# Expert rows in tiles of 128, four a round, and routing's zero rows by one indexed DMA

### Which function is being tuned?

```python
def _L0_ffn_ref(hidden_states, gate_w, w1, w3, w2, e_bias):
    E, K, H, I = 32, 4, 128, 96
    x = hidden_states.reshape(-1, H)                    # 4096 rows
    scores = sigmoid(x @ gate_w.T)
    _, topk_ids = top_k(scores + e_bias[None, :], K)
    topk_w = take_along_axis(scores, topk_ids, axis=1)
    topk_w = topk_w / sum(topk_w, axis=1, keepdims=True)
    combine = zeros((T, E)).at[arange(T)[:, None], topk_ids].add(topk_w)
    g = einsum('th,ehi->tei', x, w1)
    u = einsum('th,ehi->tei', x, w3)
    a = silu(g) * u * combine[:, :, None]
    return einsum('tei,eih->th', a, w2)
...
x = x + _L0_xattn_ref(_layernorm(x), ctx_1024, ctx_1024, ...)
x = x + _L0_ffn_ref(_layernorm(x), ...)
x = x + _L1_xattn_ref(_layernorm(x), ctx_1024, ctx_1024, mask, mask, mask, ...)
x = x + _L1_ffn_ref(_layernorm(x), ...)
```

### Which lines change?

Tiles have 128 rows instead of 256, and a round has four of them, so a round still has 512 rows. The static number of tiles is 16384/128 + 32 = 160 in place of 16384/256 + 32 = 96, hence 40 rounds in place of 48. Each upper product becomes four groups of three matmuls of 128 columns instead of two of 256. The 32 zero stores with register addresses become one indirect DMA from GpSimd among the last group's scatters: each of 128 partitions writes 32 zero rows (16 KB) at an address from `pad_at`; its source, `blank`, is filled by ScalarE after group 6, so the split of w2 moves one group ahead. The packing of `slot` into `chosen["row"]` moves from routing's close into seven steps in the rounds. The first row loads are issued ahead of the weights of the last part, not behind them.

```diff
-TILE = 256
+TILE = 128
...
-PAIRS = TILES // 2
+QUADS = TILES // 4
+WINDOW = 32
...
-        def zero_pads(engine, first):
-            engine.wait_ge(s_listed, 1)
-            bases = [engine.alloc_register(f"pad{first}_{n}") for n in range(4)]
-            for e in range(4 * first, E0, 8):
-                engine.reg_load(bases, pad_row[0:1, e:e + 4])
-                for base in bases:
-                    at = engine.snap(base, min_val=0, max_val=E0 * STRIDE - TILE)
-                    engine.dma_start(half_rows(rows_x[bass.ds(at, TILE), :]), zeros[:, :, :]).then_inc(s_zero, 16)
...
+                    if g == G - 1:                                        # tensor, after ranks(g)
+                        pe.wait_ge(s_sum, 2 * G)
+                        for quarter in range(4):
+                            last = nc.tensor.matmul(PAD_COUNT[E0 * quarter:E0 * quarter + E0, :], so_far[:, G, :], ones16[:, 0:1],
+                                                    start=True, stop=True, tile_position=(0, E0 * quarter))
+                        last.then_inc(s_pad, 1)
...
-                    if g == 5:                                            # scalar, end of group g
+                    if g == 4:
                         split(5, parts[5])
+                    if g == 6:
+                        act.wait_ge(s_parted, 6)
+                        nc.scalar.activation(blank.rearrange("p (n c) -> p n c", c=4 * D),
+                                             zeros[:, :, :].rearrange("p j c -> p (j c)").unsqueeze(1).broadcast_to(
+                                                 [P, WINDOW // 2, 4 * D]), ACT.Copy).then_inc(s_blank, 1)
...
-                zero_pads(act, 1)
...
+                    if g == G - 1:                                        # vector, after choose(g)
+                        dve.wait_ge(s_pad, 1)
+                        nc.vector.tensor_tensor(pad_at[:, :], PAD, PAD_COUNT, ALU.add).then_inc(s_pad, 1)
...
-                    if g == 6:
+                    if g == 5:
                         split(5, parts[5])
...
                     for t in range(GB):                                   # gpsimd, group g
+                        if g == G - 1 and t == 1:
+                            pool.wait_ge(s_pad, 2)
+                            pool.wait_ge(s_blank, 1)
+                            nc.gpsimd.indirect_dma_start(rows_x, bass.IndirectOffsetOnAxis(ap=pad_at[:, 0:1], axis=0),
+                                                         blank, None).then_inc(s_padded, 16)
...
-                sp.wait_ge(s_zero, 16 * (E0 + 1))                         # sync, second block
+                sp.wait_ge(s_zero, 16)
+                sp.wait_ge(s_padded, 16)
+                sp.wait_ge(s_scatter[0], 256 * (G // 2))
+                sp.wait_ge(s_scatter[1], 256 * (G // 2))
+                bases = [sp.alloc_register(f"rows{i}") for i in range(8)]
+                def load(q):
+                    if q % 2 == 0:
+                        sp.reg_load(bases, base_x[0:1, 4 * q:4 * q + 8])
+                    if q >= 4:
+                        sp.wait_ge(s_turn, q - 3)
+                    for i in range(4):
+                        at = sp.snap(bases[q % 2 * 4 + i], min_val=0, max_val=E0 * STRIDE)
+                        sp.dma_start(listed[:, q % 4, i, :], rows_x[bass.ds(at, TILE), :]).then_inc(s_listed[q % 4], 16)
+                for q in range(4):
+                    load(q)
...
                 def up(q):
-                    mine = bases[q % 3 * 2:q % 3 * 2 + 2]
-                    pe.reg_load(mine, base_w[0:1, 2 * q:2 * q + 2])
-                    for i in range(2):
+                    mine = bases[q % 3 * 4:q % 3 * 4 + 4]
+                    pe.reg_load(mine, base_w[0:1, 4 * q:4 * q + 4])
+                    for i in range(4):
                         at[q, i] = pe.snap(mine[i], min_val=0, max_val=(E0 - 1) * REC)
...
-                        for i in range(2):
+                        for i in range(4):
                             o = bank[q % 2][0:I0, i * TILE:(i + 1) * TILE]
...
+                def pack(step):                                           # vector, second block
+                    if step:
+                        dve.wait_ge(s_packed, step)
+                    if step == 0:
+                        last_ = nc.vector.tensor_tensor(packed[:, :, :], slot[:, :, :],
+                                                        shift[:, :].unsqueeze(1).broadcast_to([P, B, E0]), ALU.add)
...
+                    if q % 2 == 1 and 5 <= q < 5 + 2 * 7:
+                        pack(q // 2 - 2)
```

More of the change, by code:

```diff
@@ L1038, in sem @@
         return mem.enter_context(nc.semaphore(f"{name}_x0"))
-    def half_rows(listed_rows):
-        return listed_rows.rearrange("(j p) c -> p j c", p=P)
     record = sb("record", [P, E0, REC], F16)
@@ L1046, in experts0 @@
     ident16 = sb("ident16", [P, P], F16)
+    slot, shift = sb("slot", [P, B, E0]), sb("shift", [P, E0])
     base_x, base_w = sb("base_x", [1, TILES], I32), sb("base_w", [1, TILES], I32)
-    s_scatter, s_zero, s_late = [sem("scatter0"), sem("scatter1")], sem("zero"), sem("late")
+    s_scatter, s_zero, s_padded, s_late = [sem("scatter0"), sem("scatter1")], sem("zero"), sem("padded"), sem("late")
     with ExitStack() as routing:
@@ L1059, in experts0 @@
         raw2 = raw_even[0:I0, :].rearrange("p (e d) -> p e d", d=D)
-        table = rt("table", [P, 256 + 2 * TILES])
-        EBASE, STEP, COUNT, FIRST_ROW = table[:, 192:224], table[0:E0, 224:256], table[0:E0, 256:256 + TILES], table[0:1, 256 + TILES:]
+        table = rt("table", [P, 256 + 2 * TILES + 1])
+        EBASE, STEP, COUNT, FIRST_ROW = table[:, 192:224], table[0:E0, 224:256], table[0:E0, 256:256 + TILES], table[0:1, 256 + TILES:256 + 2 * TILES]
+        PAD = table[:, 256 + 2 * TILES:]
         half = rt("half", [P, 192], F16)
@@ L1075, in experts0 @@
         group_sum, so_far = rt("group_sum", [P, E0]), rt("so_far", [P, G + 1, E0], F16)
-        placed, slot = rt("placed", [P, GB, E0]), rt("slot", [P, B, E0])
+        placed = rt("placed", [P, GB, E0])
         slots, index = rt("slots", [P, GB, 8]), rt("index", [P, B, K0], U32)
         same = rt("same", [P, GB, K0, E0])
-        pad_row = rt("pad_row", [1, E0], I32)
         count_col, longer, tiles_col = rt("count_col", [E0, 1]), rt("longer", [E0, E0]), rt("tiles_col", [E0, 1])
@@ L1082, in experts0 @@
         row_a, row_b = rt("row_a", [1, TILES]), rt("row_b", [1, TILES])
-        shift = rt("shift", [P, E0])
-        packed, packed8 = raw3[:, :, 0:E0], raw3[:, :, E0:E0 + 8]
+        pad_at = rt("pad_at", [P, 1], U32)
         s_table, s_raw = rsem("table"), [rsem(f"raw{n}") for n in range(6)]
@@ L1091, in experts0 @@
         s_split, s_c, s_counted, s_listed = (rsem(n) for n in ("split", "choice", "counted", "listed"))
+        s_pad, s_blank = rsem("pad"), rsem("blank")
         XT = [psum[:, n, :].bitcast(F16) for n in range(2)]
         LG, RK = ([psum[:, n, 0:GB * E0], psum[:, n, 256:256 + GB * E0]] for n in (2, 3))
-        CNT, ROW = psum[:, 4, 0:128], psum[:, 4, 128:512]
+        CNT, ROW, PAD_COUNT = psum[:, 4, 0:128], psum[:, 4, 128:508], psum[:, 4, 508:509]
+        blank = raw_even[:, :].bitcast(F16)
         KV = [psum[:, 5 + n, :] for n in range(3)]
@@ L1143, in _ @@
                         store_keys(g, n)
+                    if g == 0:
+                        sp.wait_ge(s_set, 4)
+                        sp.dma_start(rows_x[E0 * STRIDE:E0 * STRIDE + TILE, :], zeros[:, 0, :]).then_inc(s_zero, 16)
                     if g == 3:
@@ L1149, in _ @@
                                      a["L1_xattn_Wo"].rearrange("(c p) h -> p c h", p=P)).then_inc(s_late, 16)
-                sp.wait_ge(s_set, 4)
-                sp.dma_start(half_rows(rows_x[E0 * STRIDE:E0 * STRIDE + TILE, :]), zeros[:, :, :]).then_inc(s_zero, 16)
-                zero_pads(sp, 0)
                 for n in range(2):
@@ L1234, in _ @@
                     keep(g, 13, 17)
[L1235 to L1238, removed]
+                pe.wait_ge(s_pad, 2)
+                nc.tensor.matmul(CNT[0:E0, 0:1], so_far[:, G, :], ones16[:, 0:1], start=True, stop=True).then_inc(s_counted, 1)
+                pe.wait_ge(s_listed, 1)
                 nc.tensor.matmul(CNT[0:E0, 64:65], UP_TO, tiles16[:, 0:1], start=True, stop=True)
                 nc.tensor.matmul(CNT[:, 96:96 + E0], tiles16[:, :], BELOW, start=True, stop=True).then_inc(s_counted, 1)
-                pe.wait_ge(s_listed, 3)
+                pe.wait_ge(s_listed, 2)
                 nc.tensor.matmul(ROW[0:1, 0:TILES], ones16[0:E0, 0:1], passed[:, :], start=True, stop=True)
-                nc.tensor.matmul(ROW[0:1, 256:256 + TILES], tiles16[:, 0:1], passed[:, :], start=True,
+                nc.tensor.matmul(ROW[0:1, TILES:2 * TILES], tiles16[:, 0:1], passed[:, :], start=True,
                                  stop=True).then_inc(s_counted, 1)
@@ L1446, in _ @@
```

(69 more changed lines are left out.)

### Where does the old version spend its time?

One profiled execution on the slowest core, in us unless ns is written; L12 is line 12 of the kernel. 1 busy time (PEld: TensorE's weight loads), 2 busy tenths in 40 slices (PEclk: granted clock), 3 DMA queues, 4 the chain that ended last, 5 costly groups with the idle time before them and its releaser, 6 DMA issues. The chain is left out here.

```text
span 1210.4 us, 27323 instructions
## 1 busy us (share of the span) xinstructions
PE 919.7 (76%) x10334; PEld 697.6 (58%) x10334; DVE 722.5 (60%) x1774; ACT 568.0 (47%) x930; POOL 614.5 (51%) x582
## 2 busy tenths in 40 slices
PE   3479988865676654399980378988889899998998
PEld 1357766542232221399980157877778777886565
DVE  3567776626677557255544465667676676564665
ACT  1157777746565563166660133333333333333554
POOL 1258898764777767144446744444362631112454
PEclk9998999957778877599995678989898998999999
DMA  5221122008548757777758102241413223000001
GB/s 166 78 67 55 64 78 76 2 13 282 217 180 273 281 190 273 201 201 202 202 158 332 40 25 91 93 127 55 161 51 131 93 83 132 12 2 1 19 18 36
DMA packets 112064, 144.03 MB, mean 119 GB/s; under 512 B 14325, under 2 KB 93090, under 8 KB 105794
## 3 DMA queue, kind: packets, MB, share of 16 engines
q1 hardware_dynamic: 74050, 110.81, 27.1%
q0 software_dynamic: 8192, 16.79, 4.5%
q10 hardware_dynamic: 29696, 14.68, 4.2%
HBM read 76.60 MB, written 65.40 MB: 117 GB/s over the span
## 5 line engine op out<-in xcount | busy, mean ns | idle before, releaser
L940 POOL DMA_INDIRECT fetched_a<-rows_y,chosen_row x128 | 122.7, 959 | 173.5 <-DVE att_a L833 121.0
L1497 POOL DMA_INDIRECT rows_x<-rows_r,index_r x128 | 137.8, 1077 | 66.3 <-issue 36.7
L450 POOL TENSOR_TENSOR p_lo_a<-probs_a,p_hi_a 128x1024 f16<-128x1024 f32 x64 | 136.0, 2129 | 46.7 <-ACT p_hi_a L313 46.6
L640 PEld LDWEIGHTS psum<-v_x_a,probs_a 128*128 128x128 f32 x1024 | 127.7, 201 | 3.2
L640 PE MATMUL psum<-v_x_a,probs_a 128*128 128x65 f32 x1024 | 128.8, 282 | 0.0
L1675 POOL TENSOR_TENSOR h_lo_t<-hidden_t,h_hi_t 96x512 f16<-96x512 f32 x48 | 55.4, 1154 | 92.3 <-ACT h_hi_t L1643 92.3
L818 DVE TENSOR_REDUCE negmax_a<-psum 128x8 f32<-128x1024 f32 x64 | 78.1, 1221 | 19.3 <-PE psum L625 10.0
L312 ACT ACTIVATE probs_a<-psum 128x1024 f32<-128x1024 f32 x64 | 65.7, 1026 | 34.5 <-PE psum L170 34.4
L359 DVE TENSOR_REDUCE negmax_a<-psum 128x8 f32<-128x1024 f32 x64 | 77.8, 1215 | 4.6 <-PE psum L186 4.4
L691 PE MATMUL psum<-wo,att_t_a 128*128 128x128 f32 x512 | 63.9, 278 | 8.2 <-ACT att_t_a L752 5.8
L691 PEld LDWEIGHTS psum<-wo,att_t_a 128*128 128x128 f32 x512 | 60.7, 192 | 15.8 <-DVE comb_t L808 4.7
(11 more groups left out here) (366 smaller groups left out, 2967.6 us busy)
## 6 DMA issues: line engine op xcount, KB each, us to landing
values<-v_out_r SPq DMA_DIRECT2D x16, 1040.0 KB
v_x_a<-values SPq DMA_DIRECT2D x16, 1040.0 KB
keys<-k_out_r SPq DMA_DIRECT2D x16, 1024.0 KB
listed_t<-rows_x SPq DMA_DIRECT2D x96, 128.0 KB, 2.4
rows_y<-result_t ACTq DMA_DIRECT2D x48, 256.0 KB, 2.4
k_a_a<-keys SPq DMA_DIRECT2D x16, 512.0 KB
k_b_a<-keys SPq DMA_DIRECT2D x16, 512.0 KB
q_pad_a<-narrow_q SPq DMA_DIRECT2D x64, 64.0 KB
```

The costliest lines, as they stand in the source:

```text
L450: nc.gpsimd.tensor_tensor(p_lo[:, s % RING0, :], probs[:, s % NPR, :], p_hi[:, s % RING0, :], ALU.subtract).then_inc(s_plo, 1)
L640: last_ = nc.tensor.matmul(PV[:, part, i * (HD + 1):(i + 1) * (HD + 1)], probs[:, s % 3, lane(part, i)], v_x[:, par, b % GB, h, :], start= ...
L940: nc.gpsimd.indirect_dma_start(fetched[:, b % NF1, k, :], None, rows_y, bass.IndirectOffsetOnAxis(ap=chosen["row"][:, b, k:k + 1], axis=0) ...
L1497: nc.gpsimd.indirect_dma_start(rows_x, bass.IndirectOffsetOnAxis(ap=index[:, g * GB + t, k:k + 1], axis=0), rows[:, g % 2, t, :, :].rearra ...
```

### How long did it take before?

| | us |
|---|---|
| median of 3 runs (lowest to highest) | 1213.49 (1211.92 to 1221.31) |
| profiled execution, its time | 1212.21 |
| profiled execution, its span | 1210.4 |
| PE / DVE / ACT / POOL busy in the span | 919.7 / 722.5 / 568.0 / 614.5 |
| PE busy from 484 to 500 us | 0.0 |
| PE busy from 510 to 634 us (124.0 us, granted clock 1.00) | 121.47 |
| last scatter into `rows_x` issued at | 484.20 |

### What was expected?

It took the rounds as bound by TensorE and the close of routing by the 32 zero stores. Rounds -16.7, close -6 and pack stalls +1.5 made -21 us: 1192 us, range 1176 to 1208.

### Did it help?

Change in run time: +2.7%.

The kernel became slower: 1248.99 us (median of 10 runs, 1238.64 to 1252.94) against 1214.16 us before (median of 10), ratio 1.027 with a 95% interval of 1.024 to 1.031. The profiled execution took 1244.81 us, span 1243.0.

A forecast was written before the change was run, and what follows sets the result against it.

The forecast's parts named there:

- The step that failed: Rounds of the first feed-forward part: doubled register loads and weight addresses cost about 0.1 us a round, 4 us over 40 rounds.
- The case in which the sequencer cannot keep up: Rounds: 24 short matmuls with new addresses miss 0.057 us each; round 3.3 us, close's gain eaten, 1222 us; slower 0.04.
- The short matmuls: Rounds: twelve matmuls of 256 columns become 24 of 128 at half the pitch, so a round stays near 2.6 us.
- The close of routing: Between last scatter and first row load: zero stores go, blank tile delays the last group about 5 us; net 6 us saved.
- The pack steps: Seven steps in the rounds, 1.2 us each on VectorE, taken as 1.5 us of stalls.
- the 16.7 us forecast for them: Rounds: eight fewer at unchanged pitch remove 20.7 us; less 4 us of address work over 40 rounds, 16.7 us remain.

### Why was the prediction wrong?

The forecast was 1192 us, faster by 1.8%; the kernel came to 1249, slower by 2.7%.

**The main cause is the address work on TensorE's own instruction stream.** The weights of a tile lie at an address held in a register, and each such address costs a register instruction ahead of the matmuls. A round has 25 register instructions and a load of four registers where it had 13 and a load of two, for the same number of rows. The rounds went from 2.585 to 4.251 us, so 39 intervals take 165.8 us where 47 took 121.5: 44 us more, though eight rounds fell away (up to 5 of them are the order of the loads, below). Four runs show it. The kernel before, given the address work of the new one and short matmuls, has rounds of 4.579 us; with the short matmuls alone, 2.619. The new kernel with constant addresses has rounds of 2.867 us and takes 1203.75 us in the median, 1.1% below the median of the kernel before (ratio on record 0.978, 0.973 to 0.983). The new kernel with the addresses of the lower products alone constant has rounds of 3.162.

**The step that failed** is the term for that work: "about 0.1 us a round for the doubled register loads and weight addresses on PE's sequencer". Between the kernel before with short matmuls and the kernel after it is 4.251 - 2.619 = 1.63 us. I took the round as bound by TensorE's columns, because TensorE was busy for nearly all of it, and read from the pitch of its matmuls that the stream could keep that pitch with twice the addresses. With all its addresses constant, the kernel before has rounds of 2.402 us: its columns needed no more, and the other 0.18 us of the 2.585 were the stream's. The length of the records hides this: 13 of 0.046 us and a load of 0.537 make 1.1 us, and even 25 with a load of 0.582 only some 1.8. But the starts of register instructions lie 0.130 us apart in the mean, in both kernels, so twelve more a round make about 1.56 us, nearly all of the 1.63. There was no room to double them into.

The case in which the sequencer cannot keep up was named, with a round of 3.3 us and 1222 us, and slower was given a chance of 0.04. Its mechanism was right and its size too small.

**The short matmuls cost nothing**, as forecast: the 24 of 128 columns kept half the pitch of 256 where nothing stood between them, and the kernel before with them took 2.619 us a round for 2.585. The Trainium skill, "TensorE: Matmul & The Clock Gate", section "Wait — 56ns, not 53.3ns?", gives about 56 ns between matmuls of 128 columns and says that matmuls and weight loads go to the engine without the sequencer's microcode. The trace agrees with the first (0.0555 to 0.057 us), and twelve more of them for 0.034 us fit the second. Where the granted clock was 0.52 (512 to 518 us), the 24 of the new kernel start an even 0.107 us apart, without the gaps of the other rounds, while the register instructions keep their 0.124 us: there the stream is the faster of the two.

**The close of routing** was forecast to save 6 us net: the 32 zero stores gone, the last group some 5 us late behind the filling of the blank tile. The first row load left 6.1 us earlier (500.2 to 494.1) and the lower part of the first round came 5.2 us earlier, with the last scatter 5.6 us later and the filling at 7.0 us for the 8.2 forecast: this term held. What the forecast missed is the order of the loads behind it. The last part's weights were moved from ahead of all row loads to between the fourth round's and the fifth's; TensorE waited 2.79 us for rows there, its granted clock then stood at 0.52 from 512 to 518 us, and the interval up to the fourth lower part was 7.45 us instead of 2.3. So the 5 us were given back; no run puts the loads back in their old order, so this is read from the trace and not tested.

**The pack steps** were put at 1.5 us of stalls. TensorE waited for VectorE in none of the profile's rows of these rounds, so the term is not seen.

**Even without the address work the rounds would not have given the 16.7 us forecast for them.** With constant addresses a round of the new kernel is 2.867 us, not 2.6, since four row loads at 0.64 us each keep SyncE busy for 2.57 us of it and the slow interval of 7.56 us is in the mean. 39 such intervals take 111.8 us, 9.7 less than the 121.5 of the kernel before; the 47 of the kernel before with constant addresses, 2.402 us each, take 112.9. The two kernels without address work take 1203.75 us (1183 to 1213) and 1206.22 (1205 to 1217), so that what smaller tiles alone gain here is about 1% at most, and a gain is not shown.

What stays open: an address instruction is 0.046 us long in the trace, and the next starts 0.124 us (median) after it; what fills the 0.08 us in between no run shows, nor why the load of four registers is 0.33 us in one kernel, 0.58 in another and 0.73 in a third. The Trainium skill, "Advanced Engine Details and Errata", section "Sequencer Loop", says that engine instructions are pushed into a queue and control instructions are executed in the sequencer's microcode. The trace agrees that the two kinds run side by side: 13 register instructions and a load cost 0.18 us a round beside 2.40 us of columns, and only those beyond cost their full interval.

### What carries over to other kernels?

Where an engine takes its operands at addresses from registers, count the register instructions and loads of a round on that engine's own stream at the interval of their starts (0.13 us here) and not at the length of their records (0.046), and set their sum beside the time of the data. A high busy share does not show which of the two bounds the round: TensorE counted as busy for 121.47 of 124.0 us before the change, and its columns needed 2.40 of 2.585 us a round. Smaller tiles that save padding double the addresses for the same data; compare that with the rounds saved before anything else. When loads are put in another order, look which round's data now stand behind the moved ones: a short wait of TensorE (2.79 us here) also costs the clock behind it (0.52 for the next 6 us).

### What did the runs show of the hardware?

- A register instruction on TensorE's stream is recorded with 0.042 to 0.046 us, but the next one starts 0.124 us after it in the median, 0.130 in the mean; the 0.124 us stay where the granted clock is 0.52. One more costs about 0.13 us where the stream sets the pace of the round.
- One that prepares four loaded values is 0.095 us, two 0.038. A load of two registers from SBUF is 0.537 us in the median, a load of four 0.582 in the kernel after, 0.332 with constant lower addresses and 0.728 in the kernel before with doubled addresses.
- 44 matmuls with 13 register instructions and a load ran in 2.62 us a round, with 17 in 3.16, with 25 in 4.25 and 4.58; without any, the 32 matmuls of the kernel before took 2.40.
- SyncE issued row loads at register addresses 0.64 us apart in the mean over 31, though the issue itself is 0.333 us in the trace; where nothing held it up their starts lie 0.52 us apart, and the rest is a register load every eighth and single issues of up to 1.9 us.
